# One graph layer's attention and its mixture of experts: W1 held stationary, spare gathers sent to separate rows, the router's gamma folded into its weights, a bias spread through PSUM

**Profiler page.** The page is one execution under the profiler, slowest core; times in us unless marked ns, Lnnn a source line. Parts: engine busy times, 40 slices in busy tenths (PEclk is TensorE's granted clock), DMA queues, the critical chain, the costliest instruction groups (busy, mean ns, idle before and its releaser), DMA issues. The chain is left out here.

```text
span 5721.6 us, 65773 instructions
## 1 busy us (share of the span) xinstructions
PE 3772.0 (66%) x15212; PEld 2665.9 (47%) x15213; DVE 3878.9 (68%) x5855; ACT 2014.0 (35%) x7614; POOL 2607.6 (46%) x2633
## 2 busy tenths in 40 slices
PE   5455075566666666666666664478986655797998
PEld 2232065344444444444444442365554655334887
DVE  6888787688888888888888765672222799703111
ACT  1111000455555555555555442333332010222332
POOL 0000358777777777777777655403442300001332
PEclk9777555688888888888888766679998577897999
DMA  3001211888888888888888997431112300400111
GB/s 103 34 34 54 92 31 52 251 242 241 241 242 240 242 241 240 242 241 241 242 240 241 200 179 175 139 128 46 55 53 74 122 0 0 143 14 23 49 53 32
DMA packets 362247, 788.16 MB, mean 138 GB/s; under 512 B 61955, under 2 KB 207536, under 8 KB 361517
## 3 DMA queue, kind: packets, MB, share of 16 engines
q0 software_dynamic: 187264, 597.05, 38.4%
q1 hardware_dynamic: 174900, 190.14, 9.7%
HBM read 641.84 MB, written 146.06 MB: 138 GB/s over the span
## 5 line engine op out<-in xcount | busy, mean ns | idle before, releaser
L1034 POOL DMA_INDIRECT at_kv<-kv_table,at_index x1920 | 1814.5, 945 | 667.1 <-issue 553.1
L1067 PE MATMUL at_sums<-at_weighted,ident 128*128 128x264 f32 x3840 | 1344.3, 510 | 872.0 <-DVE at_weighted L1175 872.0
L1067 PEld LDWEIGHTS at_sums<-at_weighted,ident 128*128 128x128 f32 x3840 | 900.9, 246 | 1285.6 <-DVE at_weighted L1175 1072.1
L1119 ACT ACTIVATE at_state<-at_state,at_fade 128x33 f32<-128x33 f32 x3840 | 870.6, 310 | 142.0 <-DVE at_state L1185 142.0
L1156 DVE TENSOR_TENSOR at_product<-at_kv,at_query 128x1024 f32<-128x1024 f32 x480 | 586.2, 1221 | 299.5 <-DMA at_kv<-kv_table,at_index 295.7
L1163 DVE TENSOR_REDUCE at_score<-at_product 128x32 f32<-128x1056 f32 x480 | 601.4, 1253 | 49.4
L1175 DVE TENSOR_TENSOR at_weighted<-at_kv,at_power 128x1056 f32<-128x1056 f32 x480 | 598.8, 1248 | 0.0
L1058 PE MATMUL at_query<-q_all,ident 128*128 x960 | 354.8, 458 | 88.4 <-PEq L887 76.6
L1110 ACT ACTIVATE at_power<-at_gap 128x32 f32<-128x32 f32 x480 | 96.5, 201 | 864.9 <-DVE at_gap L1169 864.9
L1058 PEld LDWEIGHTS at_query<-q_all,ident 128*128 128x128 f32 x960 | 236.3, 246 | 149.6 <-issue 89.3
L1727 POOL IOTA routed_slots_node<- 128x50 f32 x1 | 0.2, 173 | 666.3 <-ACTq L1724 666.3
(11 more groups left out here) (574 smaller groups left out, 6324.8 us busy)
## 6 DMA issues: line engine op xcount, KB each, us to landing
part_states<-at_state SPq DMA_DIRECT2D x480, 136.0 KB, 3.5
at_kv<-kv_table,at_index POOLq DMA_INDIRECT x1920, 4.0
kv_table<-qkv_kv SPq DMA_DIRECT2D x50, 260.0 KB, 2.1
xn<-mixture_y SPq DMA_DIRECT2D x12, 896.0 KB, 8.5
mixture_w<-in_L_ffn_W SPq DMA_DIRECT2D x16, 512.0 KB, 8.7
routed_wd<-in_L_ffn_Wd SPq DMA_DIRECT2D x8, 1024.0 KB, 11.9
extra_states<-at_empty SPq DMA_DIRECT2D x1, 6800.0 KB, 35.6
jr_more<-extra_states SPq DMA_DIRECT2D x7, 952.0 KB, 6.9
```

The costliest lines, as they stand in the source:

```text
L1034: nc.gpsimd.indirect_dma_start(kv[:, u, j, :], None, kv_dram, bass.IndirectOffsetOnAxis(ap=index[:, u, j:j + 1], axis=0)).then_inc(gathere ...
L1067: last = nc.tensor.matmul(to, ident[:], weighted[:, u % RING, j, :], start=(j == 0), stop=(j == QUAD - 1))
L1119: last = nc.scalar.activation(state[:, u % SLOTS, at], state[:, (u - 1) % SLOTS, at], ACT.Copy, scale=fade[:, u % RING, h:h + 1])
```

**Timings so far.**

- device time, median of 3 runs: 5721.67 us (5721.58 to 5724.18)
- the profiled execution: its own time: 5723.76 us
- its span, 65,773 instructions: 5721.6 us
- busy: TensorE, VectorE, ScalarE, GpSimd: 66%, 68%, 35%, 46%
- issue of kv gathers in `attend`: 1920, from about 1040 to 3510 us
- mixture tiles: 106, about 3880 to 4395 us
- granted TensorE clock, whole span: 0.796
- granted clock from 3900 to 4400 us: 1.00

**Computes.**

```python
# attention over the edges (8 heads of 32), h = layernorm(x)
s = jnp.einsum('ehd,ehd->eh', q[row], k[col])
p = jnp.exp(s - segment_max(s, row)[row])
out = segment_sum(p / segment_sum(p, row)[row] * v[col], row)
x = x + out.reshape(n, 256) @ Wo + bo
# mixture, its input a layernorm of x
xn = (x - mu) * rsqrt(var + EPS) * gamma + beta
logits = xn @ Wr + br
w_full = softmax over the two largest logits, 0 elsewhere
for e in range(8):
    h = gelu(xn @ W1[e] + b1[e], approximate=False)
    y = y + (h @ W2[e] + b2[e]) * w_full[..., e, None]
```

**Modification.**

1. Part tables: lanes with no part get the first edge 1610 x lane instead of 0. The masks stay.
2. `join_and_route`: the bias `bo` is loaded to one partition and spread over 128 by a product with ones into PSUM, from where VectorE adds it to x. The router's weights are multiplied by gamma once, and beta x Wr + br is made once and added to all logits at the end; the product with `br` for each tile goes, and ScalarE's two activations for each tile (scale gamma, bias beta) become one copy.
3. `mixture_tiles`: W1 of the tile's expert is copied by VectorE to a fixed buffer and is the stationary side of the first product (16 matmul instructions of 128 columns), so that the hidden values come out with the hidden channel on the partitions. b1 is then the bias of the gelu, which ScalarE takes from PSUM in four pieces of 128 x 128. VectorE's add of b1, the four transposes and ScalarE's copy go. The second product of a tile comes in its own round and not one later. b1 is loaded with channels on partitions, by four DMAs in place of one.

```diff
 assert QUADS % SLOTS == 0 and QUADS <= 512
+APART = (E - P) // P
 assert RE % HOTS == 0 and HOTS % 2 == 0 and (RE // HOTS) % 2 == 1
 
 
...
@@ -796,11 +799,14 @@
                                             part_two[:, at].unsqueeze(2).to_broadcast(short), ALU.mult).then_inc(values_ready, 1)
 
                 dve.wait_ge(values_used, NPART // SIXES)
-                link(nc.vector.tensor_copy(parts.first_edge[:], ps[:, 1, 0:NSORT]))
                 link(nc.vector.tensor_copy(two_int[:], ps[:, 1, NSORT:2 * NSORT]))
                 link(nc.vector.tensor_scalar(parts.row[:], two_int[:], 8, None, ALU.arith_shift_right))
                 link(nc.vector.tensor_scalar(size_int[:], two_int[:], 255, None, ALU.bitwise_and))
                 link(nc.vector.tensor_copy(parts.sorted_size[:], size_int[:]))
+                link(nc.vector.tensor_scalar(unused[:], parts.sorted_size[:], 0.0, None, ALU.is_equal))
+                link(nc.vector.tensor_scalar(anywhere[:], iota_part[:], float(APART), None, ALU.mult))
+                link(nc.vector.scalar_tensor_tensor(out=parts.first_edge[:], in0=unused[:], scalar=anywhere[:, 0:1],
+                                                    in1=ps[:, 1, 0:NSORT], op0=ALU.mult, op1=ALU.max))
                 link(nc.vector.tensor_scalar(size_int[:], size_int[:], QUAD - 1, None, ALU.add))
                 link(nc.vector.tensor_scalar(size_int[:], size_int[:], 2, None, ALU.arith_shift_right))
                 link(nc.vector.tensor_copy(most[:], size_int[:]))
...
         pt, po, px, pr = (bank(0), bank(1)), (bank(2), bank(3)), (bank(4), bank(5)), bank(6)
+        wide_bias, wide_br = bank(7)[:, 0:D], bank(7)[:, D:D + EX]
...
             def _(sp):
                 sp.dma_start(cuts[:, 0:CPP * P], parts.cut_dram.unsqueeze(0).to_broadcast([HEADS, CPP * P])).then_inc(cuts_loaded, 16)
-                sp.dma_start(bias[:], bias_dram.unsqueeze(0).to_broadcast([P, D])).then_inc(x_loaded, 16)
+                sp.dma_start(bias[:], bias_dram.unsqueeze(0)).then_inc(bias_loaded, 16)
...
             @block.tensor
             def _(pe):
+                pe.wait_ge(bias_loaded, 16)
+                nc.tensor.matmul(wide_bias, ones[0:1, :], bias[:], start=True, stop=True).then_inc(bias_spread, 1)
                 pe.wait_ge(fetched, 16 * CPP)
...
                     pe.wait_ge(xt_ready, b + 1)
                     to = pr[:, b * EX:(b + 1) * EX]
                     for c in range(DC):
-                        nc.tensor.matmul(to, xt[:, b % 2, c * P:(c + 1) * P], wr_sb[:, c, :], start=(c == 0), stop=False)
-                    nc.tensor.matmul(to, ones[0:1, :], br_sb[:], start=False, stop=True).then_inc(routed, 1)
+                        last = nc.tensor.matmul(to, xt[:, b % 2, c * P:(c + 1) * P], scaled_wr[:, c, :], start=(c == 0), stop=(c == DC - 1))
+                    last.then_inc(routed, 1)
 
                 pe.wait_ge(w_loaded, 80)
+                pe.wait_ge(wr_scaled, 2 * DC)
+                for c in range(DC):
+                    nc.tensor.matmul(wide_br, wide_beta[:, c, :], wr_sb[:, c, :], start=(c == 0), stop=False)
+                nc.tensor.matmul(wide_br, ones[0:1, :], br_sb[:], start=False, stop=True).then_inc(br_spread, 1)
...
@@ -1444,10 +1463,7 @@
                     if b >= 2:
                         act.wait_ge(routed, b - 1)
                     act.wait_ge(px_ready, b + 1)
-                    for c in range(DC):
-                        last = nc.scalar.activation(xt[:, b % 2, c * P:(c + 1) * P], px[b % 2][:, c * P:(c + 1) * P],
-                                                    ACT.Identity, bias=beta[:, c:c + 1], scale=gamma[:, c:c + 1])
-                    last.then_inc(xt_ready, 1)
+                    nc.scalar.copy(xt[:, b % 2, :], px[b % 2][:, 0:D]).then_inc(xt_ready, 1)
...
-                dve.wait_ge(x_loaded, 48)
-                link(nc.vector.tensor_tensor(x[:], x[:], bias[:].unsqueeze(1).to_broadcast([P, NX, D]), ALU.add))
+                dve.wait_ge(x_loaded, 32)
+                dve.wait_ge(bias_spread, 1)
+                link(nc.vector.tensor_tensor(x[:], x[:], wide_bias.unsqueeze(1).to_broadcast([P, NX, D]), ALU.add))
+                dve.wait_ge(w_loaded, 80)
+                for c in range(DC):
+                    nc.vector.tensor_scalar(scaled_wr[:, c, :], wr_sb[:, c, :], gamma[:, c:c + 1], None, ALU.mult).then_inc(wr_scaled, 1)
+                    nc.vector.tensor_scalar(wide_beta[:, c, :], ones[:], beta[:, c:c + 1], None, ALU.mult).then_inc(wr_scaled, 1)
                 near(0)
...
                 order_b = order[:].unsqueeze(1).to_broadcast(shape)
+                dve.wait_ge(br_spread, 1)
+                link(nc.vector.tensor_copy(br_all[:], wide_br))
                 dve.wait_ge(routed, NX)
-                link(nc.vector.tensor_copy(logits[:], pr[:, 0:NX * EX].rearrange("p (b e) -> p b e", e=EX)))
+                link(nc.vector.tensor_tensor(logits[:], pr[:, 0:NX * EX].rearrange("p (b e) -> p b e", e=EX),
+                                             br_all[:].unsqueeze(1).to_broadcast(shape), ALU.add))
...
         rows = sb("rows", [P, 4, D])
         xt = sb("xt", [P, 2, D])
-        raw = sb("raw", [P, 2, H])
         hidden = sb("hidden", [P, 2, H])
-        hidden_t = sb("hidden_t", [P, 2, H])
+        w1_at = sb("w1_at", [P, 2, DC, H])
         y = sb("y", [P, 2, D])
-        px = ctx.enter_context(nc.psum_tensor("mx_px", [P, 512], F32))
-        ph = ctx.enter_context(nc.psum_tensor("mx_ph", [P, 2, 512], F32))
-        pt = ctx.enter_context(nc.psum_tensor("mx_pt", [P, 2, 512], F32))
+        px = ctx.enter_context(nc.psum_tensor("mx_px", [P, 2, 512], F32))
...
                 def spread_x(i, k, first=False):
                     if not first:
-                        act.wait_ge(h_product, i - 1)
+                        act.wait_ge(h_product, i * HC - HC)
                     act.wait_ge(x_turned, i + 1)
                     for c in range(DC):
-                        last = nc.scalar.activation(xt[:, k, c * P:(c + 1) * P], px[:, c * P:(c + 1) * P],
+                        last = nc.scalar.activation(xt[:, k, c * P:(c + 1) * P], px[:, k, c * P:(c + 1) * P],
                                                     ACT.Identity, bias=beta[:, c:c + 1], scale=gamma[:, c:c + 1])
                     last.then_inc(xt_ready, 1)
 
                 def gelu(i, k, first=False):
+                    e, = load_experts(nc, expert_of, i, mybir.EngineType.Activation)
                     if not first:
-                        act.wait_ge(h_turned, i - 1)
-                    act.wait_ge(raw_ready, i + 1)
-                    nc.scalar.activation(hidden[:, k, :], raw[:, k, :], ACT.Gelu).then_inc(hidden_ready, 1)
+                        act.wait_ge(y_product, i - 1)
+                    for hc in range(HC):
+                        act.wait_ge(h_product, i * HC + hc // 2 * 2 + 2)
+                        nc.scalar.activation(hidden[:, k, hc * P:(hc + 1) * P], ph[:, k, hc // 2, hc % 2 * P:(hc % 2 + 1) * P], ACT.Gelu,
+                                             bias=b1_sb[:, hc, bass.ds(e, 1)]).then_inc(hidden_ready, 1)
 
                 def step(i, k, first=False, more=2):
                     if more > 0:
                         gelu(i + 1, 1 - k, first and i == 0)
-                    if not first or i > 1:
-                        act.wait_ge(y_product, i - 1)
-                    act.wait_ge(h_turned, i + 1)
-                    nc.scalar.copy(hidden_t[:, k, :], pt[:, k, :]).then_inc(hidden_t_ready, 1)
                     if more > 1:
                         spread_x(i + 2, k)
...
-                def add_b1(i, k, first=False):
+                dve.wait_ge(loaded, 16 * (2 * EX + 3 + HC))
+
+                def pick_w1(i, k, first=False):
                     e, = load_experts(nc, expert_of, i, mybir.EngineType.DVE)
                     if not first:
-                        dve.wait_ge(hidden_ready, i - 1)
-                    dve.wait_ge(h_product, i + 1)
-                    nc.vector.tensor_tensor(raw[:, k, :], ph[:, k, :], b1_sb[:, bass.ds(e, 1), :].rearrange("p a n -> p (a n)"),
-                                            ALU.add).then_inc(raw_ready, 1)
+                        dve.wait_ge(h_product, i * HC - HC)
+                    nc.vector.tensor_copy(w1_at[:, k, :, :], w1_sb[:, bass.ds(e, 1), :, :].rearrange("p a c h -> p (a c) h")).then_inc(w1_ready, 1)
 
...
-                add_b1(0, 0, True)
+                for i in range(2):
+                    pick_w1(i, i, True)
                 for i in range(4):
-                    add_b1(i + 1, (i + 1) % 2, i == 0)
-                    if i > 0:
-                        add_b2(i - 1, (i - 1) % 2, (i - 1) // 2 or None)
+                    pick_w1(i + 2, i % 2)
+                    add_b2(i, i % 2, i // 2 or None)
                 with dve.Fori(1, ROUNDS) as s:
                     for k in range(4):
-                        add_b1(s * 4 + k + 1, (k + 1) % 2)
```

(112 more changed lines are left out.)

**Outcome.** The kernel now needs 2.6% less time.

| | before | after |
|---|---|---|
| device time, median | 5721.8 us (4 runs) | 5572.27 us (4 runs, 5569.53 to 5573.82) |
| ratio, 95% interval | | 0.9739 [0.9726, 0.9753] |
| the profiled execution: own time, span | 5723.76, 5721.6 us | 5573.82, 5571.7 us |
| first and last issue of a kv gather | 1021.8, 3497.4 us | 1023.0, 3503.6 us |
| first turn of the projection | 3634.8 us | 3627.2 us |

The time fell by 149.5 us. The differences between these marks say where: up to the last kv gather +6.2 us, from there to the projection 13.8 us less, projection and router 21.5 less, slots and tables 0.1 less, mixture 117.6 less, all behind it 3.1 less. They add up to 149.9 us, the difference of the spans.

The account below looks back on a forecast made before the run. The attention's end, set by kv gathers, and the mixture's tiles, with PE mostly busy, were taken to carry the sum. Savings of 80 us (attention), 59 (mixture) and 8 (router), together 147, gave 5575 us, range 5530 to 5650.

Parts of the forecast that it names:

- the four turns: Mixture tile: the four turns of the gelu values go, 0.43 us of PE a tile.
- The attention's end: Last kv gathers, from 3200 us: about 190 go at 41 in 50 us, taking 230 us, not 310; 80 us saved.
- The mixture: Mixture tiles: a tile falls from 4.86 to 4.3 us; 106 x 0.56 = 59 us saved.
- TensorE's wait for ScalarE: Mixture tile: most of PE's wait for ScalarE goes, 0.4 of 0.5 us.
- The first product: Mixture tile: 16 instructions of 128 columns take 1.72 to 2.1 us, taken as 2.0, where four took 1.72.
- The router: Router stage: the bias product goes, 22.8 us of PE in 49 tiles, of which 8 us are counted as saved.
- the claim that VectorE set the first half: Router stage: VectorE sets its first half, so only 8 us of the bias product's 22.8 us count.
- The strongest other side: Mixture's weight loads unhidden at 0.19 us: tile 5.4 us, 55 us lost, 5690 us; with spare groups slow too, 5769 us.
- Its second half: Attention's end: spare groups stay slow, their same 512 rows read over and over; with unhidden weight loads, 5769 us.

**Why the prediction was right in its time and wrong in its parts.**

The forecast of 5575 us met 5572.27 us, but as a sum of three terms of which none had the right size; that they met is luck. The main cause of the measured gain is the mixture, 117.6 of 149.9 us: TensorE no longer waits for ScalarE in each tile, which is worth 0.73 us a tile (about 77 us in all), and it no longer makes the four turns, which with the narrower products leaves a gain of 0.40 us a tile. The errors of the terms cancelled.

- **The attention's end: 80 us forecast, none gained (the last gather came 6 us later).** The forecast took it that all lanes of the last block pointed at first edge 0 and that the change put 1610 x lane in its place, as the description of the kernel and of the change has it. Neither holds. The slow end is real: from 3200 us on, 29 to 32 gathers in 50 us beside 41, before and after. Its cause was named rightly too, many lanes of one gather reading one row. What failed is the step from the diff to the data. Worked out from the inputs, 46 of the 480 steps are spare and run on a block in which 117 of 128 lanes hold a first edge of 206250 or more, behind the last edge, as the empty parts were ranked with it; all the columns there are padding, column 0, so these lanes all read one kv row. The change takes the larger of that and 1610 x lane (at most 204470), so it altered 7 lanes. With the first edge of empty lanes replaced outright, the kernel took 5488.5 us, 0.9599 of before where the change had 0.9739: 1.4% or 80 us more, the very sum forecast, and the gathers at the end went at 41 in 50 us.

- **The mixture: 59 us forecast, 117.6 measured.** Two terms were too small.
  - *TensorE's wait for ScalarE, counted as 0.4 us a tile, was worth 0.73.* With ScalarE's order alone changed in the old kernel (x spread ahead of the gelu) a tile took 4.13 us and not 4.86, and the kernel 5635.0 us beside 5717.6. The idle time on the row was only 0.50 us; but the second product, recorded as 1.89 us, is followed 2.39 us after its start with the stop and 1.73 without, as the next product then starts before the record of this one ends. That is 0.66 us. And the first product is followed by the turns some 0.1 us sooner, 1.71 us and not 1.81. So about two thirds of the mixture's gain, 77 of 118 us, is to be had without W1 standing still; they come from ScalarE no longer keeping the next tile's x behind a gelu of 0.63 us. In the changed kernel ScalarE is done with the next tile's x 0.32 us before TensorE needs it.
  - *The first product was put at 2.0 us, 0.28 above the old one, and takes 1.78, 0.07 above.* The forecast took the old one for 1.72 us; the trace has 1.81 us from its start to what follows with the stop and 1.71 without, and the sixteen narrow instructions take 1.78: the sixteen weight loads, 1.97 us together, are all but hidden beside products of 1.95. So nearly all of the four turns' 0.43 us stays as a gain, from 4.13 to 3.73 us a tile. With four turns put back the changed kernel went to 4.17 us a tile and 5615.5 us, so nothing but TensorE sets it now. The Trainium skill, page "TensorE: Matmul & The Clock Gate", section "Back-to-back issue gap", has the spacing of small products set by weight load and product together, pipelined; by that the trace agrees, with 0.11 us from product to product although a load is recorded as 0.19 us.

- **The router: 8 us forecast, 21.5 measured in its stretch.** That the product with the bias goes from TensorE was the right reason: with it put back in each tile the kernel took 5594.4 us, ratio 0.9773, and the stretch 181.5 us beside 152.7; with ScalarE's two activations put back instead, 5576.5 us and 155.9. What was wrong is the claim that VectorE set the first half: that holds for the first 40 us of the 174 alone, where VectorE was busy for 35.6 us and TensorE for 28.3. In the next 40 TensorE was busy for 36.4 us at a granted clock of 0.77, and VectorE for 32.1; with the product gone it is VectorE's 37.1 of 40, at 0.96. So most of the product's 22.8 us counted, and not 8 of them: the medians of the two kernels with one half put back differ by 18.0 us. With the product back the same 40 us show TensorE busy for 38.7 at a granted clock of 0.62; how much of the loss is the product's own time and how much the lower clock was not told apart. The size is less certain than the sign: the same old code took 174 us in one profile and 165 in another.

- **Not forecast: 13.8 us ahead of the projection.** VectorE's 13.2 us add of the bias had both inputs in SBUF, and GpSimd's first scatter of the extra states beside it took 13.73 us. With the bias read from PSUM the scatter took 1.00 us. With the bias in SBUF again it took 13.74 us, ending 0.9 us behind the add, and the kernel took 5583.5 us; the bias's load to all partitions, which came back too, was issued 66 us ahead of the scatter. A gather beside another add with both inputs in SBUF (4.56 us) took 5.14 us, where its neighbours took 0.95. The forecast had priced this part as nothing, since the add itself stays as long. The Trainium skill, page "SBUF — State Buffer", section "Who interferes with whom", says that a VectorE instruction with two SBUF inputs contends with a GpSimd instruction that reads SBUF, and that one with at most one SBUF input, outside the two-port modes, doesn't; the trace agrees, 13.73 us against 1.00.

So the time was hit because 80 us that never came were made up by 59 us more in the mixture, 13.5 more in the router's stretch and the 13.8 ahead of the projection.

The strongest other side, weight loads of 0.19 us that can't be hidden and a tile of 5.4 us, did not happen. Its second half, spare groups that stay slow, did, though not for the reason given, the same 512 rows read over and over: with the lanes truly on different rows those groups too read the same 512 rows in each step, and ran at the full 41 gathers in 50 us.

**What to carry to other kernels.**

When a change sets an address or a mask for empty lanes, work out what the lanes hold at that point, from the inputs, before counting the gain: a maximum with what is there is not a replacement. When an engine waits for another each tile, ask first whether the other's order of work can be turned round; here that alone was worth two thirds of the stage's gain. And read what GpSimd is doing beside each long VectorE instruction: an operand moved to PSUM can free it, though the instruction gets no faster.

**What the runs showed of the hardware that was not expected.**

- A gather of 128 rows of 2080 bytes lands 3.8 to 3.9 us after its issue where the lanes read different rows, and 8.4 us where most of them read one row; the rate falls from 241 to 178 GB/s while the DMA engines show busier, 0.96 beside 0.84. The share alone doesn't tell it: in the changed kernel's last windows it is 0.74 to 0.78 at 173 to 177 GB/s. Whether the slow part lies in the memory or in the engines was not tried.
- Where TensorE stopped for 0.50 us a tile, getting rid of the stop gave 0.73 us: the idle time on the row was less than what the wait cost, as products that follow without a stop overlap (1.73 us from start to start where one is recorded as 1.89).
- GpSimd's store of a mixture tile takes 1.36 us in the mean of 106, where it took 0.99 before. In most tiles it starts 0.05 us after VectorE's copy of W1 (0.69 us), which the kernel before didn't have, and takes 1.50 us; in a tile where it starts 0.23 us ahead of the copy it takes 1.05:

```profile
3927.57 0.69 DVE L1919 COPY mx_w_at<-mixture_w 128x1024 f32 x1 [0.22 <-issue]
3927.62 1.50 POOL L1857 DMA_INDIRECT mixture_y<-mx_y,back_at  x1 [0.94 <-DVE mx_y L1926]
...
3931.36 1.05 POOL L1857 DMA_INDIRECT mixture_y<-mx_y,back_at  x1 [0.96 <-DVE mx_y L1926]
...
3931.59 0.69 DVE L1919 COPY mx_w_at<-mixture_w 128x1024 f32 x1 [0.51 <-PE mx_ph L1960]
```

  It is off the path here, since four more turns on TensorE were paid in full; that the copy causes it was not tried.
